# A transformer block on one core: the first warm-up group of TensorE replaced by products over 53 rows, with reads of both banks by VectorE and ScalarE

**Profile.** How to read it: one execution, slowest core, us unless ns; L and a number is a source line. 1 busy time by engine, 2 the same in 40 slices (tenths; PEclk the granted TensorE clock), 3 DMA queues, 4 the chain that set the end, 5 groups by cost and what they waited for, 6 DMA issues and landing times.

```text
span 617.0 us, 13024 instructions
## 1 busy us (share of the span) xinstructions
PE 587.3 (95%) x4080; PEld 349.6 (57%) x4080; DVE 494.2 (80%) x1258; ACT 319.1 (52%) x593; POOL 299.8 (49%) x504
## 2 busy tenths in 40 slices
PE   8889788999999999999999999999999999999995
PEld 7544354654656555664556546574556646446674
DVE  5488968996799859988599877989599877993766
ACT  2139514558347645477246644476255653576262
POOL 1315794447275535465175534564265452655234
PEclk9999998999999999999999999999999999999998
DMA  6866706025451083603543063602554053700101
GB/s 182 273 177 225 215 27 178 2 73 151 124 168 38 3 239 110 162 1 109 164 153 87 1 212 113 176 10 67 172 148 125 1 177 96 201 6 3 36 1 35
DMA packets 47724, 68.49 MB, mean 111 GB/s; under 512 B 4857, under 2 KB 43641, under 8 KB 44793
## 3 DMA queue, kind: packets, MB, share of 16 engines
q1 hardware_dynamic: 47691, 68.08, 37.3%
HBM read 38.44 MB, written 29.36 MB: 110 GB/s over the span
## 4 chain that ended last, share of the span: by engine, by line
PE 76%; DVE 6%; ACT 5%; POOL 5%; DMA 4%; issue 4%; SPq 1%; POOLq 0%; DVEq 0%
PE ring L699 16%; PE max_bank L614 10%; PE acc L648 9%; PE ring L636 9%; PE acc L716 7%; PE ring L591 7%; PE ring L672 4%; ACT probs L776 4%; PE ring L598 4%; DMA k_stack<-k_slots 2%; PE max_bank L619 2%; PE ring L656 2%; POOL probs L1046 2%; PE ring L685 1%; POOL tern_down L1089 1%
## 5 line engine op out<-in xcount | busy, mean ns | idle before, releaser
L776 ACT ACTIVATE probs<-ring 128x512 f32<-128x512 f32 x320 | 170.6, 605 | 45.8 <-PE ring L636 44.2
L1046 POOL TENSOR_SCALAR_AFFINE_SELECT probs<-probs 128x256 f32<-128x256 f32 (+1 forms) x320 | 121.1, 404 | 127.9 <-ACT probs L776 127.2
L900 DVE CUSTOM_DVE_ANT_0 max_bank<-max_bank,causal_wide 128x384 f32<-128x384 f32 (+1 forms) x256 | 157.1, 637 | 14.1 <-PE max_bank L614 10.9
L614 PE MATMUL max_bank<-k_stack,q_stack 112*128 112x384 bf16 (+3 forms) x512 | 122.2, 301 | 6.2 <-DVE neg_max L900 2.1
L1082 POOL TENSOR_TENSOR hidden_lo<-hidden,hidden_hi 128x512 f16<-128x512 f32 (+1 forms) x72 | 75.2, 1050 | 63.4 <-ACT hidden_hi L807 63.1
L636 PE MATMUL ring<-q_stack,k_stack 114*128 114x512 bf16 (+3 forms) x512 | 103.6, 300 | 1.4 <-DVE attn L925 0.5
L795 ACT ACTIVATE gating<-ring,tanh_scale 128x512 f32<-128x512 f32 (+1 forms) x72 | 45.9, 639 | 74.1 <-PE ring L699 74.1
L648 PE MATMUL acc<-probs,v_ones 128*32 128x512 f32 (+3 forms) x1024 | 79.9, 437 | 2.8 <-POOL probs L1046 2.8
L614 PEld LDWEIGHTS max_bank<-k_stack,q_stack 112*128 112x128 bf16 x512 | 46.2, 98 | 52.2 <-DVE neg_max L900 13.5
L904 DVE TENSOR_REDUCE neg_max<-max_bank 128x2 f32<-128x512 f32 (+1 forms) x96 | 63.8, 686 | 11.5 <-PE max_bank L619 9.7
L636 PEld LDWEIGHTS ring<-q_stack,k_stack 114*128 114x128 bf16 x512 | 44.6, 97 | 49.3 <-issue 17.4
(11 more groups left out here) (109 smaller groups left out, 882.4 us busy)
## 6 DMA issues: line engine op xcount, KB each, us to landing
q_stack<-qk_scratch SPq DMA_DIRECT2D x15, 768.0 KB, 6.2
k_stack<-k_slots SPq DMA_DIRECT2D x15, 768.0 KB, 7.6
qk_scratch<-qk_parts SPq DMA_DIRECT2D x16, 384.0 KB, 3.1
k_slots<-qk_parts SPq DMA_DIRECT2D x16, 384.0 KB, 2.6
xin<-x_dram SPq DMA_DIRECT2D x8, 512.0 KB, 3.5
qk_scratch<-qk_parts SPq DMA_DIRECT2D x16, 256.0 KB, 3.0
k_slots<-qk_parts SPq DMA_DIRECT2D x16, 256.0 KB, 2.3
res<-x_dram SPq DMA_DIRECT2D x8, 512.0 KB, 3.5
```

The costliest lines, as they stand in the source:

```text
L614: mm = pe.matmul(max_bank[k][:, width * i:width * (i + 1)], q_stack[0:MAX_ROW, 4 * g + h, P * tile:P * (tile + 1)], k_stack[0:MAX_ROW, 4 * ...
L776: rg.drained(act.activation(probs[:, g % 2, n, :], rg.bank(step)[:, :], ACT.Exp), step)
L900: dve.tensor_tensor_reduce(scores, scores, causal_wide[:, SEQ - width:SEQ], -1.0, LOWEST_START, ALU.add, ALU.min, neg_max[:, g, first_col: ...
L1046: return pool.affine_select(out=v, in_=v, compare_op=ALU.is_ge, fill=0.0, base=0, pattern=([[0, blocks]] if blocks > 1 else []) + [[1, P]] ...
```

**Old kernel.**

| | before |
|---|---|
| time, median of 2 runs | 619.4 us (618.72 to 620.09) |
| span of the profiled execution | 617.0 us |
| PE busy | 587.3 us (95%) |
| DVE busy | 494.2 us (80%) |
| ACT busy | 319.1 us (52%) |
| POOL busy | 299.8 us (49%) |
| PE share of the chain that ended last | 76% |

**Reference program.**

```python
def attention(x):                       # per sequence
    q, k, v = split(x @ Wqkv + bqkv, 3)
    scores = einsum('bhid,bhjd->bhij', q, k) / sqrt(16)
    scores = scores + slopes * (j - i), masked where j > i
    return (einsum('bhij,bhjd->bhid', softmax(scores), v)) @ Wo + bo

def ffn(x):
    wu, wg, wd = ternary(W_up), ternary(W_gate), ternary(W_down)
    return (silu(x @ wu.T) * (x @ wg.T)) @ wd.T

x = layernorm(x + attention(x))
out = layernorm(x + ffn(x))
```

**Patch.** The step filler.0 now computes products with a contraction over 53 partitions, alternately on partitions 0 to 52 (into bank 0 of the pair) and 64 to 116 (into bank 1), mixed with products of bf16 and float32 over all rows. The two accumulator banks become one tensor. After the last product VectorE runs four reductions over both banks at once; then ScalarE copies both banks to a new tile and squares the input tile. TensorE waits for all six of these before filler.1. What the six compute is read by nothing else. On TensorE, bias_fold stands between filler.0 and filler.1 and has no such wait; on VectorE and ScalarE the new work stands at the place of filler.0 in the list, ahead of VectorE's bias_fold and of ScalarE's qk.2.

```diff
-        acc = [ctx.enter_context(nc.psum_tensor(f"acc{i}", [P, 512], F32)) for i in range(2)]
+        acc_pair = ctx.enter_context(nc.psum_tensor("acc_pair", [P, 2, 512], F32))
+        acc = [acc_pair[:, i, :] for i in range(2)]
+        rows_kept = sb("rows_kept", [P, 16], F32)
+        squares = sb("squares", [P, 2, 512], F32)
+        warm_filled, warm_read = sem("warm_filled"), sem("warm_read")
...
 # TensorE
+                    elif step == ("filler", 0):
+                        warm = v_ones[:, :, :, :].rearrange("p t h c -> p (t h c)").bitcast(F16)
+                        pe.wait_ge(dve_consts, 1)
+
+                        def rows64(u, n, at=0):
+                            r = slice(64 * u, 64 * u + 53)
+                            return pe.matmul(acc[u][:, at:at + n], warm[r, 0:P], warm[r, 512:512 + n], start=True, stop=True)
+
+                        for _ in range(3):
+                            rows64(0, 512)
+                            rows64(1, 512)
+                        for _ in range(4):
+                            rows64(0, P)
+                            rows64(1, P)
+                        for _ in range(3):
+                            rows64(0, 384)
+                            rows64(1, 384)
+                        for _ in range(4):
+                            pe.matmul(acc[0][:, 0:P], ident_bf[:, :], causal[:, :], start=True, stop=True)
+                            rows64(0, 256)
+                            rows64(1, 256)
+                        for _ in range(3):
+                            rows64(0, 256)
+                        for _ in range(3):
+                            rows64(1, 256)
+                        for _ in range(2):
+                            for h in range(4):
+                                pe.matmul(acc[0][32 * h:32 * (h + 1), 0:P], v_ones[:, 0, h, :], ones[:, :], start=True, stop=True)
+                            rows64(0, 256)
+                            rows64(1, 256)
+                            pe.matmul(acc[0][:, 0:P], ones[:, :], ones[:, :], start=True, stop=True)
+                            rows64(0, 256)
+                            rows64(1, 256)
+                        rows64(0, 512)
+                        rows64(1, 512).then_inc(warm_filled, 1)
                     elif kind == "filler":
+                        if step[1] == 1:
+                            pe.wait_ge(warm_read, 6)
                         for _ in range(FILLERS[step[1]]):
                             pe.matmul(acc[1][:, 0:P], ones[:, :], ones[:, :], start=True, stop=True)
...
 # ScalarE
+                    elif step == ("filler", 0):
+                        act.wait_ge(warm_read, 4)
+                        act.activation(squares[:, :, :], acc_pair[:, :, :], ACT.Copy).then_inc(warm_read, 1)
+                        act.wait_ge(warm_read, 5)
+                        act.activation(squares[:, :, :].rearrange("p a b -> p (a b)"), xin[:, :, :].rearrange("p t d -> p (t d)"),
+                                       ACT.Square, accum_out=rows_kept[:, 15:16]).then_inc(warm_read, 1)
...
 # VectorE
+                    elif step == ("filler", 0):
+                        dve.wait_ge(warm_filled, 1)
+                        for at, n in ((0, 512), (2, 384)):
+                            dve.tensor_reduce(rows_kept[:, at:at + 2], acc_pair[:, :, 0:n], AX_X, ALU.max, negate=True).then_inc(warm_read, 1)
+                        dve.tensor_reduce(rows_kept[:, 4:8], acc_pair[:, :, :].rearrange("p a (h j) -> p (a h) j", h=2), AX_X, ALU.max,
+                                          negate=True).then_inc(warm_read, 1)
+                        dve.tensor_reduce(rows_kept[:, 8:12].rearrange("p (a h) -> p a h", a=2), acc_pair[:, :, 0:2 * P].rearrange("p a (h j) -> p a h j", h=2), AX_X,
+                                          ALU.max, negate=True).then_inc(warm_read, 1)
```

**Predicted.** TensorE, busy 95% of the span, was taken to bound the kernel. Max.0.0 coming 6.0 us late plus 1.5 us from a lower clock made 7.5 us, giving 627.0 us, slower by 1.2%, range 623.0 to 630.5 us.

**After the run.** Run time went up by 1.1%.

The changed kernel takes 626.11 us (median of 2 runs, 625.72 to 626.49), the kernel before 619.4 us. The ratio is 1.0113 with a 95% interval of 1.0077 to 1.0149; the medians are 6.7 us apart.

What follows compares the result with a forecast made beforehand.

Steps and rivals of the forecast that it cites:

- The new products: TensorE's filler.0: 48 16-bit products at 4.8 us and 10 float32 at 2.3 us, estimated at 6.5 us, ending near 17.3 us.
- A serial tail of reads: Between filler.0 and filler.1: VectorE's reductions, then ScalarE's copy and square, 6.9 us with handovers, making filler.1 7.2 us late.
- 1.20 us of slack before the first row maxima: TensorE's idle wait for k_stack before max.0.0, taken off the 7.2 us delay, so that max.0.0 comes 6.0 us late.
- The clock was to fall: After TensorE idles some 5.8 us: 3 us at half speed in qk.2 and qk.3, costing about 1.5 us more.
- no slower if the pairs overlapped fully: Strongest way to end not slower: full overlap, the clock holds, looser waits take back the rest, giving 620 us.
- A load of a function table for the square: On ScalarE: this, or the clock staying down longer, gives 630 us; chance of slower by over 2% put at 0.05.
- Everything behind was to shift by the delay: Behind max.0.0: all shifts, and with TensorE busy 95% of the span no place takes the delay back.

**Why the prediction was right, and where its terms missed.**

The forecast was 627.0 us with a range of 623.0 to 630.5 us; 626.11 us were measured, 1.13% slower. The main cause of the loss is TensorE's wait in front of the second filler group: it stood still for 5.09 us while VectorE read both banks and then ScalarE copied them and squared the input, none of which anybody needs, and the stop brought the granted clock to 0.50 for 6.83 us. With that wait moved behind the first row maxima (the first step of TensorE that needs the stacked rows), all else kept, these start at 23.39 us instead of 30.36 us (23.56 us before the change), and the ratio falls from 1.0113 to 1.0049.

- The new products were to end near 17.3 us: they end at 17.23 us. They take 6.0 us against an estimate of 6.5 us; this execution began them 0.46 us later. With the new products alone, without the reads and the wait, the kernel took 619.72 us beside 619.18 us, a ratio of 1.0013 [0.9979, 1.0047].
- A serial tail of reads was put at 6.9 us: it is 6.15 us, from 17.23 to 23.38 us. The mis-sized term is VectorE's, 3.8 us instead of 4.3 us: a reduction over 1,024 columns, 512 in each bank, took 1.22 us and overlapped the next, where two times 0.66 us were put down. ScalarE's two took 2.2 us, as forecast; its copy of both banks took 1.02 us, less than twice the 598 ns of one bank. So the second filler group started 6.4 us late, not 7.2 us.
- 1.20 us of slack before the first row maxima were to be taken off: they were used up. The step ahead of the maxima ended 8.2 us late, the maxima began 6.80 us late.
- The clock was to fall while TensorE is partly idle and cost 1.5 us in the next products for q and k (qk.2 and qk.3): it fell, and cost 1.8 us, but 1.0 us of it in the second filler group and 0.8 us in those products. With 20 extra products keeping TensorE busy through the wait the clock stayed at 1.00, and the kernel took 624.61 us [ratio 1.0077 to 1.0110]. With the old full-row products in place of the new ones the clock fell all the same, at 19.06 us, and the kernel took 624.97 us: so it is the stop that brings the clock down, not the 53 rows.
- It was to be no slower if the pairs overlapped fully, the clock held and looser waits behind took back the rest: the pairs did overlap, yet the new products ended 1.8 us later than the old (17.23 us against 15.40 us, 0.46 us of it by their later start), the reads came behind them, and the clock didn't hold. A load of a function table for the square, which was to make it 630 us, didn't come: either kernel has one such load, at 0.8 us.
- Everything behind was to shift by the delay, with no place that takes it back: not so. At 98 us 1.63 us came back, since the profiled execution of the kernel before had a stretch at half clock there that the changed one didn't have, and near 150 us 1.22 us went again, to a slow landing of one of two small transfers. That the two nearly cancelled is luck, and the tail, put 0.8 us too long, made up for the clock, put 0.3 us too cheap: both made the sum look better than its steps.

What stays open: with the wait moved behind the first row maxima the kernel is still 0.49% slower [0.29%, 0.69%]. Leaving out ScalarE's reads as well changes nothing (622.27 us, ratio 1.0047), so it isn't ScalarE. In both traces about 1.5 us come between 146 and 160 us, with a wait for the same small transfers, the slower of which landed in 3.3 us instead of 1.7 us; it was slow in the trace with the new products alone too (3.1 us), and not in that with the old products and the reads, nor in that with TensorE kept busy (1.7 us in each). Whether the change brings this on or chance does wasn't settled. Nor was the share of the new products: with part of the clock's scatter taken out (last section) they alone stand 1.8 us above the kernel before, and the moved wait 3.0 us, so more than half of what is left may be theirs. No run had the old products together with the moved wait.

On the clock, the Trainium skill (TensorE: Matmul & The Clock Gate, Part 1) says that the gate follows how busy TensorE has been, and that the monitor isn't aligned with the kernel's start, so that one kernel differs from run to run. The runs here agree: the clock fell when TensorE stood still for 5.09 us and held when it was kept busy, and the mean granted clock of one kernel ranged from 0.990 to 0.999 over 36 runs.

**What to carry to other kernels.**

Make the engine that bounds the kernel wait where its result is needed, not where it is convenient: the same wait, placed behind the first row maxima, cost nothing at the start of this kernel. A stop of the bounding engine costs its length and what the clock takes afterwards, so shortening it may give less than it seems: without ScalarE's two instructions the stop was 2.24 us shorter (2.85 us instead of 5.09 us), but the half clock took 1.26 us more of the products behind it, and the kernel took 625.02 us beside 626.11 us, which the scatter of the runs doesn't tell apart. Look also at what a shift does to stretches at low clock elsewhere in the span before crediting or blaming the change for the whole difference.

**What the runs showed of the hardware.**

**The low clock outlasts its cause.** In the five traces that have stretches at 0.50 ahead of the end of the span, each is 3.41 us or 6.83 us long. In the three kernels where TensorE stood still for 2.85 us or more ahead of the second filler group (the changed kernel, that with the old products in place of the new, and that without ScalarE's two instructions), the clock fell 1.77, 2.04 and 2.09 us after TensorE's last product, and stayed low although TensorE was computing for 3.50 us of the 6.83 us in the changed kernel. A stop of 2.38 us, in the kernel with the new products and no reads, passed without a fall.

**Much of the scatter of the runs is the clock.** Over the 36 runs of the kernel before beside the experiments, the mean granted clock ranges from 0.990 to 0.999 and the time from 617.15 to 624.00 us. Span times clock, which is the span that the same run would have at full clock if TensorE bounded all of it, is 614.1 us on average with a standard deviation of 0.8 us, where the times have 1.5 us. The same product, as a mean over the runs, is 615.9 us for the new products alone, 617.1 us with the wait moved, 617.0 us with the wait moved and ScalarE's two instructions left out, 616.9 us for the reads behind the old products, 618.8 us without ScalarE's two instructions, 619.1 us with TensorE kept busy and 619.7 us for the changed kernel (two runs only). The 1.8 us of the new products alone, give or take 0.8 us (two standard errors), don't show in the plain times. The measure takes off too much where part of a stretch at half clock fell into a stop of TensorE, as in the changed kernel.

**The pairs did overlap.** The first 20 products of the changed kernel, 10 pairs on the two halves of the rows, took 1.53 us for 6,400 columns. In the same trace a product of 512 columns over all rows (30.59 us) was followed by the next one 0.22 us later; at that rate the 6,400 columns would take 2.75 us. The Trainium skill (TensorEngine Tiling (Array Packing), Key Properties) says that tiles of the array work in parallel, and the trace agrees, with 1.53 us against 2.75 us. At one column a cycle of 2.4 GHz, one product after another would take 2.67 us, an estimate by the steps that the Trainium skill (TensorE: Matmul & The Clock Gate, Part 2) describes.
